# Eight-core adaLN and FFN chain: scales spread by TensorE, the cond gather later, and units 11 to 20 decoded in another order

## What was changed

The scales of gate and up units 0 to 6 are no longer loaded as 128 equal-by-16 rows, but as 8 rows; four products of PE with an 8 x 128 matrix of ones and zeros spread them over 128 partitions into PSUM banks 2 to 5, and `weights` reads them there. The other scales come as one chunk for units 7 to 13 and one for the down units. The gather of the cond weight on GpSimd also waits until group 1's codes are in. Before y's products PE runs 32 products whose results aren't used. The copy of y on ACT moves from slot (3, 3) to (4, 1) and the silus and multiplies of h move later. The steps are now counted by piece p = 2g + h (piece 0 and 1 are the halves of unit 0, piece p is unit p - 1 from there on). Slots 0 to 6 keep the alternation of four and three; from there on both engines follow a written list, in which pieces 12 to 16 (units 11 to 15) are interleaved with each other, and 17 to 21 (units 16 to 20) mostly follow. `all_quads(1)` comes after unit 17 rather than after unit 18.

```diff
-SC_CHUNKS = ((0, 1), (1, 4), (4, 9), (9, 14), (14, 21))
+SC_ROWS = 8
+SC_BANKS = (2, 3, 4, 5)
+SPREAD_UNITS = 2 * len(SC_BANKS) - 1
+SC_CHUNKS = ((SPREAD_UNITS, GU_UNITS), (GU_UNITS, UNITS))
...
-SLOTS = GROUPS + 1
-SILU_AT = {(4, 1): 0, (4, 2): 1, (5, 1): 2, (6, 0): 3, (7, 0): 4, (8, 0): 5, (9, 0): 6, (9, 1): 7}
-MUL_AT = {(4, 3): 0, (5, 1): 1, (5, 3): 2, (6, 2): 3, (7, 2): 4, (8, 2): 5, (9, 2): 6, (9, FRONT): 7}
-ADD_AT = {(10, 1): 0, (11, 2): 1}
-Y_AT = (3, 3)
+SLOTS = 7
+SILU_AT = {(5, 0): 0, (5, 2): 1, (6, 0): 2, (6, 3): 3}
+MUL_AT = {(5, 2): 0, (5, 4): 1, (6, 2): 2}
+Y_AT = (4, 1)
-WAIT_FOR_Q, WAIT_FOR_QI = 10, 9
+WAIT_FOR_COND, WAIT_FOR_Q, WAIT_FOR_QI = 32, 10, 9
...
+        scale_rows = at("scale_rows", r_gu, [SC_ROWS, SPREAD_UNITS * 2 * P], F32)
...
+        def scale_psum(g):
+            return ps[:, SC_BANKS[g], 0:len(h_batch(g)) * 2 * P]
+
...
                 a, b = SC_CHUNKS[i]
                 if a < GU_UNITS:
                     n = slice(a * 2 * P, b * 2 * P)
-                    sp.dma_start(scale_gu[:, n], sc_gu[:, n]).then_inc(scale_in[i], 16)
+                    sp.dma_start(scale_gu[:, n], sc_gu).then_inc(scale_in[i], 16)
                 else:
                     n = slice((a - GU_UNITS) * DN_SHARE, (b - GU_UNITS) * DN_SHARE)
                     sp.dma_start(scale_dn[:, n], sc_dn[:, n]).then_inc(scale_in[i], 16)
...
             sp.dma_start(ring.bitcast(I32)[:, 0:HEAD + half(0)], first).then_inc(first_in[0], 16)
             sp.dma_start(code(0, 1, I32), nf_q[0][:, half(0):2 * half(0)]).then_inc(first_in[1], 16)
+            sp.dma_start(spread_f[:], spread).then_inc(spread_in, 16)
+            sp.dma_start(scale_rows[:], sc_rows).then_inc(scale_rows_in, 16)
             load_q(1)
-            load_scales(0)
             load_q(2)
             sp.dma_start(xt[:], x_t.rearrange("k p s -> p k s")).then_inc(x_in, 16)
-            load_scales(1)
             load_q(3)
-            load_scales(2)
             load_q(4)
+            load_scales(0)
             load_q(5)
             sp.dma_start(ident_f[:], ident).then_inc(ident_in, 16)
-            load_scales(3)
             load_w1g(0)
             load_q(6)
             sp.wait_ge(pe_y, 1)
             load_w1u(0)
             load_q(7)
             load_q(8)
-            load_scales(4)
+            load_scales(1)
             load_q(9)
             load_w1g(1)
             load_w1u(1)
...
             pool.iota(lane[:], pattern=[[0, 1]], base=0, channel_multiplier=1).then_inc(lane_done, 1)
             pool.wait_ge(index_done, 4)
+            pool.wait_ge(q_in[1], 16)
             gather(cond_f[:], cond_w, 0, cond_in)
             pool.wait_ge(pe_y, 1)
             gather(a_f[:], lora_a, 1, a_in)
...
         @block.scalar
         def _(act_):
-            def step(h, k, g):
+            def step(p, k):
+                g, h = divmod(p, 2)
                 read, written, a, b = CHAIN[k]
                 if k >= 1:
-                    act_.wait_ge(step_done[h][k - 1], g + 1)
+                    act_.wait_ge(step_done[p], k)
                 elif g == 0:
                     act_.wait_ge(first_in[h], 16)
                 else:
                     act_.wait_ge(q_in[g % RING], 16 * (g // RING + (g % RING > 0)))
                 act_.activation(code(g, h, written), code(g, h, read), ACT.Copy, scale=a, bias=b
-                                ).then_inc(step_done[h][k], 1)
+                                ).then_inc(step_done[p], 1)
 
             def silu_h(j):
                 us = h_batch(j)
...
                                         ).then_inc(y_done, 1)
                     if (g, i) in SILU_AT:
                         silu_h(SILU_AT[g, i])
-                    if g < GROUPS:
-                        step(0, i, g)
-                    if g >= 1 and i < BACK:
-                        step(1, FRONT + i, g - 1)
+                    if g == 1 and i < BACK:
+                        step(1, FRONT + i)
+                    step(2 * g, i)
+                    if g >= 2 and i < BACK:
+                        step(2 * g - 1, FRONT + i)
+
+            step(14, 0)
+            step(12, 4)
+            step(14, 2)
+            step(16, 1)
+            step(14, 4)
+            step(15, 0)
+            step(14, 6)
+            step(16, 3)
+            step(13, 5)
+            silu_h(4)
+            step(13, 6)
+            silu_h(5)
+            step(16, 6)
+            step(15, 4)
+            step(17, 0)
+            step(18, 0)
+            silu_h(6)
+            step(17, 1)
+            step(18, 1)
+            silu_h(7)
+            step(17, 2)
+            step(18, 2)
+            step(19, 0)
+            step(17, 4)
+            step(20, 0)
+            step(18, 5)
+            step(20, 1)
+            step(19, 3)
+            step(20, 2)
+            step(19, 4)
+            step(21, 0)
+            step(19, 6)
+            step(21, 1)
+            step(20, 6)
+            step(21, 3)
+            step(21, 4)
+            step(21, 5)
+            step(21, 6)
 
             act_.wait_ge(pe_t, 1)
             act_.activation(t_sb[:], ps[0:R_ROWS, T_BANK, 0:S], ACT.Copy, scale=0.5).then_inc(t_done, 1)
...
         @block.vector
         def _(dve):
-            def step(h, k, g):
+            def step(p, k):
+                g, h = divmod(p, 2)
                 read, written, a, b = CHAIN[k]
                 if k >= 1:
-                    dve.wait_ge(step_done[h][k - 1], g + 1)
+                    dve.wait_ge(step_done[p], k)
                 elif g == 0:
                     dve.wait_ge(first_in[h], 16)
                 else:
                     dve.wait_ge(q_in[g % RING], 16 * (g // RING + (g % RING > 0)))
                 dve.tensor_scalar(code(g, h, written), code(g, h, read), a, b, ALU.mult, ALU.add
-                                  ).then_inc(step_done[h][k], 1)
-
-            def weights(g, h):
+                                  ).then_inc(step_done[p], 1)
+
+            def weights(p):
+                g, h = divmod(p, 2)
                 u = first_unit(g) + (h if g else 0)
                 for i, (a, _) in enumerate(SC_CHUNKS):
                     if u == a:
                         dve.wait_ge(scale_in[i], 16)
-                dve.wait_ge(step_done[h][len(CHAIN) - 1], g + 1)
-                if u < GU_UNITS:
+                dve.wait_ge(step_done[p], len(CHAIN))
+                if u < SPREAD_UNITS:
+                    dve.wait_ge(pe_scale, g + 1)
+                    scale = scale_psum(g)[:, (u - first_unit(g)) * 2 * P:(u - first_unit(g) + 1) * 2 * P]
+                elif u < GU_UNITS:
                     scale = scale_gu[:, u * 2 * P:(u + 1) * 2 * P]
                 else:
                     scale = scale_dn[:, (u - GU_UNITS) * DN_SHARE:(u - GU_UNITS + 1) * DN_SHARE]
...
                 for i in range(FRONT + 1):
                     if (g, i) in MUL_AT:
                         h_mul(MUL_AT[g, i])
-                    if (g, i) in ADD_AT:
-                        add_x(ADD_AT[g, i])
-                    if g < GROUPS and i < FRONT:
-                        step(1, i, g)
+                    if g == 1 and i < BACK:
+                        step(0, FRONT + i)
+                    if i < FRONT:
+                        step(2 * g + 1, i)
                     if g >= 2 and i == 1:
-                        weights(g - 2, 1)
-                    if g >= 1 and i < BACK:
-                        step(0, FRONT + i, g - 1)
+                        weights(2 * g - 3)
+                    if g >= 2 and i < BACK:
+                        step(2 * g - 2, FRONT + i)
                 if g >= 1:
-                    weights(g - 1, 0)
-            weights(LAST, 1)
-            for o in range(len(ADD_AT), HK):
-                add_x(o)
+                    weights(2 * g - 2)
+
+            weights(11)
+            step(14, 1)
+            step(16, 0)
+            step(12, 5)
+            step(14, 3)
+            step(12, 6)
+            step(16, 2)
+            step(14, 5)
+            weights(12)
+            step(13, 4)
+            step(15, 1)
+            step(16, 4)
+            step(15, 2)
+            step(16, 5)
+            step(15, 3)
+            weights(13)
+            weights(14)
+            step(15, 5)
+            h_mul(3)
+            step(15, 6)
+            h_mul(4)
+            weights(15)
+            weights(16)
+            h_mul(5)
+            h_mul(6)
+            h_mul(7)
+            step(17, 3)
+            step(18, 3)
+            add_x(0)
+            step(18, 4)
+            step(19, 1)
+            step(17, 5)
+            step(19, 2)
+            step(17, 6)
+            step(18, 6)
+            weights(17)
+            weights(18)
+            step(20, 3)
+            step(19, 5)
+            step(20, 4)
+            add_x(1)
+            step(20, 5)
+            weights(19)
+            step(21, 2)
+            weights(20)
+            weights(21)
+            add_x(2)
+            add_x(3)
 
```

(23 more changed lines are left out.)

## The program it belongs to

```python
# x: (8, 128, 512) float32, one row of 8 per core; all weights are the same for all cores
def layer0(x, weight, ids, gate_q, gate_absmax, up_q, up_absmax, down_q, down_absmax):
    y = einsum('bsi,boi->bso', x, weight[ids])            # (512, 512) weight picked by id
    Wg = NF4_CODE[gate_q] * absmax_of_each_64             # (1792, 512), codes are int32 of 0..15
    Wu = NF4_CODE[up_q] * absmax_of_each_64               # (1792, 512)
    Wd = NF4_CODE[down_q] * absmax_of_each_64             # (512, 1792)
    h = silu(y @ Wg.T) * (y @ Wu.T)
    return h @ Wd.T

def layer1(x):
    gate, up = lora(x, W_gate, A_gate, B_gate), lora(x, W_up, A_up, B_up)       # 512 -> 1376, rank 16
    z = lora(silu(gate) * up, W_down, A_down, B_down)                          # 1376 -> 512
    # then an int8-like FFN of width 256: z in bfloat16, quantised by its row's largest value,
    # gate and up products, silu, clip to +-10, quantised again, down product
    return quantised_ffn(z)

x = x + layer0(x)
x = x + layer1(x)
```

## Baseline

| what | value |
|---|---|
| median time, 3 runs (range) | 149.95 us (149.66 to 150.16) |
| time of the profiled execution | 150.67 us |
| its span, slowest core (all cores) | 148.9 us (146.4 to 148.9) |
| busy share of the span: PE, DVE, ACT, POOL | 74%, 60%, 54%, 9% |
| chain that ended last: PE, DVE, ACT, DMA | 50%, 25%, 12%, 10% |
| moved by DMA | 28.61 MB, mean 192 GB/s |

### Its profile

One profiled execution on the slowest core, in us unless ns is written; L12 is line 12 of the kernel. 1 busy time (PEld: TensorE's weight loads), 2 busy tenths in 40 slices (PEclk: granted clock), 3 DMA queues, 4 the chain that ended last, 5 costly groups with the idle time before them and its releaser, 6 DMA issues.

```text
span 148.9 us, 1781 instructions; the slowest of 8 cores (146.4 to 148.9 us)
## 1 busy us (share of the span) xinstructions
PE 109.9 (74%) x716; PEld 97.1 (65%) x716; DVE 89.4 (60%) x149; ACT 79.9 (54%) x98; POOL 13.3 (9%) x16
## 2 busy tenths in 40 slices
PE   0000194099986868686769999999999999998882
PEld 0000193099975758585669999999999735466762
DVE  0646499999179999999969936005920400019152
ACT  3649499975699999999999910000002100031210
POOL 0300004700000000000000000495000000000000
PEclk9999999956998888888876888888888888888887
DMA  4999999999999999999999986000000000000002
GB/s 124 291 322 287 331 287 299 343 334 343 324 327 368 316 336 326 335 348 321 293 299 318 233 222 261 21 0 4 0 0 0 4 0 0 0 0 0 0 0 70
DMA packets 8087, 28.61 MB, mean 192 GB/s; under 512 B 640, under 2 KB 1680, under 8 KB 7568
## 3 DMA queue, kind: packets, MB, share of 16 engines
q1 hardware_dynamic: 7696, 26.62, 56.3%
q0 software_dynamic: 384, 1.89, 4.1%
HBM read 28.25 MB, written 0.26 MB: 191 GB/s over the span
## 4 chain that ended last, share of the span: by engine, by line
PE 50%; DVE 25%; ACT 12%; DMA 10%; issue 1%; SPq 1%; DVEq 0%
PE ps L549 16%; DVE ring L394 13%; ACT ring L339 10%; DMA ring<-in_nf_q 10%; PE ps L530 9%; PE ps L609 8%; DVE ring L409 8%; PE ps L515 6%; PE ps L602 2%; PE ps L651 2%; PE ps L636 2%; PE ps L566 2%; DVE ht L417 1%; PE ps L644 1%; ACT q_t L376 1%
## 5 line engine op out<-in xcount | busy, mean ns | idle before, releaser
L339 ACT ACTIVATE ring<-ring 128x1024 f32<-128x1024 f32 (+4 forms) x77 | 71.7, 1009 | 7.1 <-DMA ring<-in_nf_q 5.2
L394 DVE TENSOR_SCALAR ring<-ring 128x1024 f32<-128x1024 f32 (+4 forms) x77 | 48.3, 671 | 11.3 <-DMA ring<-in_nf_q 6.7
L515 PE MATMUL ps<-yt,ring 128*128 128x128 f32 x224 | 33.4, 317 | 13.9 <-DVE ring L409 7.9
L515 PEld LDWEIGHTS ps<-yt,ring 128*128 128x128 f32 x224 | 31.5, 228 | 15.8 <-DVE ring L409 9.6
L549 PE MATMUL ps<-x1t,w1g 128*128 128x128 f32 x88 | 19.9, 314 | 0.0
L549 PE MATMUL ps<-x1t,w1u 128*128 128x128 f32 x88 | 19.7, 311 | 0.0
L541 PE MATMUL ps<-xt,cond_f 128*128 128x128 f32 x32 | 5.8, 365 | 18.1 <-DMA xt<-in_x_t 18.1
L530 PE MATMUL ps<-ht,ring 128*128 128x128 f32 x112 | 16.6, 319 | 2.2 <-DVE ring L409 1.6
L530 PEld LDWEIGHTS ps<-ht,ring 128*128 128x128 f32 x112 | 15.9, 231 | 2.6 <-DVE ring L409 1.9
L541 PEld LDWEIGHTS ps<-xt,cond_f 128*128 128x128 f32 x32 | 5.6, 278 | 18.1 <-issue 18.1
L409 DVE SCALAR_TENSOR_TENSOR ring<-ring,scale_gu 128x1024 f32<-128x1024 int32 (+1 forms) x15 | 17.2, 1148 | 0.0
(11 more groups left out here) (55 smaller groups left out, 70.1 us busy)
## 6 DMA issues: line engine op xcount, KB each, us to landing
ring<-in_nf_q SPq DMA_DIRECT2D x10, 1024.0 KB, 21.8
w1g<-in_w_g SPq DMA_DIRECT2D x4, 704.0 KB, 25.9
w1u<-in_w_u SPq DMA_DIRECT2D x4, 704.0 KB, 24.1
w1d<-in_w_d SPq DMA_DIRECT2D x2, 1280.0 KB, 26.0
scale_dn<-in_sc_dn SPq DMA_DIRECT2D x1, 1792.0 KB, 26.7
scale_gu<-in_sc_gu SPq DMA_DIRECT2D x2, 640.0 KB, 19.8
consts<-in_rows SPq DMA_DIRECT2D x1, 1152.0 KB, 18.6
wqg<-in_wq_gu SPq DMA_DIRECT2D x1, 1024.0 KB, 18.1
```

What stands on the lines that cost most here:

```text
L339: act_.activation(code(g, h, written), code(g, h, read), ACT.Copy, scale=a, bias=b).then_inc(step_done[h][k], 1)
L394: dve.tensor_scalar(code(g, h, written), code(g, h, read), a, b, ALU.mult, ALU.add).then_inc(step_done[h][k], 1)
L515: mm = pe.matmul(ps[:, GU_BANKS[j], (slot + g) * P:(slot + g + 1) * P], w[:, (2 * k + g) * P:(2 * k + g + 1) * P], yt[:, k, :], start=(k = ...
```

## On the chip

Change in run time: -4.6%.

The changed kernel takes 143.54 us (median of 10 runs, 142.89 to 144.41) against 150.62 us of the kernel before beside it: 7.1 us less, a ratio of 0.9539 with a 95% interval of 0.9506 to 0.9573. The prediction was 141.5 us with a range of 138.8 to 145.5. The profiled execution took 143.08 us and its span is 141.3 us, 7.6 us shorter than before.

The account below looks back on a forecast made before the run. Decoding was taken to bound the kernel until unit 15's weights at 75.8 us. Loads, PE's catching up and order, about 3 us each, took 9 us off 149.95, about 141, set to 141.5 us for waits between engines; range 138.8 to 145.5.

Parts of the forecast that it names:

- The bound: Until 75.8 us decoding bounds the kernel; from unit 15's weights on PE runs unbroken to the quantised FFN.
- The loads: ACT's 5.2 us wait for codes: fewer scales before unit 7 and the held-back gather give back about 3 us.
- PE's catching up: ACT's 3.6 us wait for PE at its silus: later silus and a warm PE remove about 3 us.
- The order: Ahead of unit 15's weights: 119 steps instead of 134; six fewer on DVE, the scarcer engine, so 3 us count.
- the sum of 9 us: Loads, PE's catching up and order together bring unit 15's weights to about 67 us.
- PE's burst: Units 11 to 15 nearly back to back may cost PE 1 us; the first down unit should give that back.
- Behind unit 15: Work unchanged; 6.4 us of layer 1 cover decoding of units 16 and 17, the second such part the last three.
- The way to a slower end: Added products delay y past its ACT place, stalling both engines, or units 16 to 20 come late: 152 us; slower 0.05.

Follow-up runs that it names:

- The first half of the change alone: Changed kernel with the old alternation from slot 7 on and `all_quads(1)` after unit 18 again: 145.73 us, ratio to before 0.9642.
- the second half alone: Changed kernel with old scale loads, gather not held, no unused products, old places of y, silus and multiplies; written lists stay: 148.72 us, ratio 0.9848.

## Looking back

### Why the prediction was right, and which term was mis-sized

The kernel takes 143.54 us, 7.1 us less than before, inside the predicted range and 2.0 us above the predicted 141.5. The forecast took 8.5 us off the 149.95 us known for the kernel before; beside the changed kernel that one took 150.62 us. So 0.7 us of the 2.0 us is the starting number, and 1.4 us is what the sum took off too much. **The main cause is that ScalarE (ACT) and VectorE (DVE) decode earlier, so that TensorE (PE) gets its last gate and up and first down weights earlier: the weights of unit 15 were done at 75.8 us before and at 66.9 us after.** The larger share comes from the front of the kernel (fewer scales loaded, the gather held back, y's copy and the silus later): with it alone, and the old order of steps, the kernel took 145.73 us. With the written order, the end of the profile stood 79.6 us behind the weights of unit 12, whether these came at 61.7, 66.7 or 67.2 us.

*The bound: right for the kernel before, moved in the changed one.* The forecast said that decoding bounds the kernel until unit 15's weights, and that PE then runs unbroken to the quantised FFN, so that what counts is how much earlier unit 15's weights come. Before, that is so. In the changed kernel the unbroken work begins three units earlier, with unit 12 at 61.71 us, and unit 15's weights lie ready for 2.8 us; what counts is unit 12. Its weights came 3.3 us earlier than before (61.7 instead of 64.9 us), and PE then reached unit 15 after 8.0 us instead of 10.9 us.

*The loads, about 3 us: about right in size.* ACT's wait for codes fell from 5.2 to 2.2 us (over the eight cores from 4.3 to 6.0 us down to 1.7 to 3.4 us). Starting the gather at once again, and nothing else, made the kernel 147.07 us: a second wait of 1.82 us for codes came back, and x arrived so late that, behind the 9.75 us of unused products, ACT also waited 2.02 us for y. The Trainium skill, DMA: Bandwidth & Descriptors, "Rules for kernel authors", says that transfers issued from different engines interleave on the same 16 DMA engines. By that rule a gather issued by GpSimd takes its share from the codes issued by SyncE, and the trace of that run agrees: with the gather started at once x came late enough to start PE on the unused products at 20.57 us instead of 15.08 us (over the eight cores at 18.9 to 20.6 us instead of 14.8 to 16.6 us).

*PE's catching up, about 3 us: about right in size, half wrong in its reason.* The forecast gave it to later silus and a warm PE. ACT's wait for PE in the middle of the decoding fell from 3.6 us to 0.53 us. It is the later places of y's copy and of the silus that did it, not a warm PE. With the old places the kernel took 148.00 us, with 3.83 us of waiting for y and 1.88 us for a silu on the slowest core (0.9 to 3.8 us for y over the eight); without the unused products, at the later places, it took 143.35 us, the same as with them. How much of the 3.83 us the unused products themselves made is open, as the old places without them weren't tried. Holding the gather back and the later places belong together: held back, y was ready at 28.5 us instead of 23.9 us, which only a later place can bear.

*The order, 3 us, and the sum of 9 us: right, in part by luck.* The forecast summed the three to unit 15's weights at 67 us, and they were done at 66.9 us. But its parts missed in opposite directions. The first half of the change alone, with the old order, brought unit 15's weights to 71.0 us, 4.8 us earlier than before and not the 6 us of the first two terms; the order brought them another 4.1 us and not 3. Averaged over the eight cores it was 5.2 and 3.6 us. The forecast counted six steps of DVE less; the written lists also put three multiplies of h behind unit 15's weights, 0.33, 0.33 and 0.20 us on DVE's chain before. In time the first half alone gave 5.2 us (145.73 us) and the second half alone 2.2 us (148.72 us). The second gives less than it brings unit 15's weights forward because it does not bring unit 12's forward: alone, it had them at 67.2 us, against 64.9 us before.

*PE's burst, 1 us: this is the term that was mis-sized.* The forecast let PE lose 1 us by doing units 11 to 15 back to back, and gain 1 us back at unit 15. Measured, PE began unit 15 at 69.7 us, 2.8 us behind its weights, where before it began at once. It gained back 3.18 - 2.13 = 1.05 us at unit 15 and 0.4 us at the first part of layer 1, both of which had run at a fallen clock before (length, busy, clock, DMA share, GB/s of PE in the kernel before):

```profile
76.00:78.00 2.00, 2.00 (x13) 0.64 1.01 311
78.00:80.00 2.00, 2.00 (x11) 0.50 1.02 334
```

So 8.9 - 2.8 + 1.4 = 7.5 us, against the 7.6 us that the span got shorter. Of the 2.8 us, 1.3 are the clock: after 2.32 us of idling PE did units 12 and 13 in 5.85 us, with the granted clock at 0.50 from 64 to 66 us; with the gaps filled by unused products it stayed at 0.81, PE did them in 4.56 us and the kernel took 142.70 us. The fall of the clock that the forecast counted as won at unit 15 had moved to unit 12. The rest, 1.5 us, is work: four units whose weights came within 5.3 us, at 2.1 us of PE each.

*Behind unit 15: right.* Units 16 and 17, and then 18 to 20, were ready when PE came to them, units 16 and 17 by only 0.3 us (weights at 77.5 us, PE at 77.84 us); the chain has no wait between 61.71 us and the quantised FFN. The way to a slower end, y late past its place on ACT, did not come with the places of the change. With the old places it came in part, and the 148.00 us are still less than the kernel before took.

### What to carry to other kernels

When two engines feed a third, state what a new order does to the feeding as well as to its end: work brought forward as a burst is bounded by the consumer, so count from the first unit of the burst, not from the last. A transfer that is held back so that others land earlier moves its own consumer, and every in-order wait on that consumer must move with it. Before paying for warming products, look whether the warmed work is on the path at all; here filling the two gaps of 1.16 and 2.32 us ahead of the unbroken work was worth about 1 us (142.70 against 143.54 us), and 32 products at the start nothing (143.35 us without them). When several terms of a forecast act on the same moment, take them back one by one: a sum that comes out right can hold two misses that cancel.

### What the runs showed of the hardware

The 32 unused products ahead of y's did not only fail to help, they came with a lower clock later. In the changed kernel the granted clock fell from 1.00 to 0.81 at about 24 us, while they and y's products ran, and after the 2.30 us gap behind y to 0.55 between 32 and 36 us; the 88 products of units 0 to 10 took 25.03 us, on the other seven cores 23.75 us. Without the unused products it stayed at 1.00 until 38 us and then went to 0.81 (it was 0.87 from 38 to 40 us), and the 88 took 22.68 us. In stretches of 2 us of PE (length, busy, clock, DMA share, GB/s), first of the changed kernel, then of the one without warming:

```profile
22.00:24.00 2.00, 2.00 (x20) 1.00 1.06 341
24.00:26.00 2.00, 2.00 (x17) 0.81 0.93 316
...
32.00:34.00 2.00, 2.00 (x12) 0.55 1.01 335
```

```profile
26.00:28.00 2.00, 2.00 (x11) 1.00 0.93 347
...
34.00:36.00 2.00, 2.00 (x20) 1.00 1.09 348
...
40.00:42.00 2.00, 2.00 (x17) 0.81 0.92 270
```

The first row without warming shows a limit of the clock's column: it reads 1.00, but y's products, the first after 11.95 us of idling, ran at 11 records in 2 us, as at a clock of 0.50, and not at the 20 of 34 to 36 us. The count of records beside the clock tells which it is.

A granted clock of 0.50 is the 1.2 GHz level, and 1.00 is 2.4 GHz; 0.81 is what the slowest core of every kernel of this case settled at under steady work. The Trainium skill, TensorE: Matmul & The Clock Gate, Part 1, tells of a peak-current limiter that takes a die to 13/16 of its clock, 0.81, once three of its cores run dense products, and holds it while the load lasts. By that rule products that do nothing only bring the limit on earlier, and the two traces agree: 0.81 from about 24 us with warming, from about 38 us without.
